# A four-layer graph network on one core: last tiles in packed words, and one copy per bank in the sums of the first build

### What does this kernel compute?

```
counts[s, d]      = number of edges from node s to node d            (for the three attentions)
weights_in[s, d]  = sum of edge_weight over these edges              (a_in  = segment_sum(feat_in[src] * iw, dst))
weights_out[d, s] = sum of edge_weight_n2 over these edges           (a_out = segment_sum(feat_out[dst] * ow, src))
```

### What was edited?

Three edits, in both builds.

The last tile numbers (below 2048) of two pairs of buckets share a word, eleven bits each, and only the second bucket of each pair is kept, since only that one is waited for. 625 words become LASTS = 156, and the load for four turns takes two words and not eight. A shift and a mask take out the number. VectorE makes the words in two operations of 156 columns in place of one of 625.

In the first build the two stagings become one tile `stage_both[lane, which, bucket, column]`, and one copy with one more dimension moves counts and weights of both buckets of a bank (two copies where the staging wraps). Some buffers move; VectorE clears the columns 125 to 255 of `diag` ahead of the first build.

The view of the records is `p t c` and not `p c t`; loads and readers are rewritten to it.

```diff
-        pay_c = view(o_b, LANES, T1 * C_REC).rearrange("p (t c) -> p c t", c=C_REC)
+        pay_c = view(o_b, LANES, T1 * C_REC).rearrange("p (t c) -> p t c", c=C_REC)
...
-        ends_i = view(o_ends + NB, 1, NB).bitcast(I32)
+        ends_i = view(o_ends + NB, 1, LASTS).bitcast(I32)
...
-        stage_in = view(o_ohw + 4 * CT_G * P, LANES, 3 * PAIRS * P).rearrange("p (b k) -> p b k", k=P)
+        o_both = o_ohw + 4 * CT_G * P
+        stage_both = view(o_both, LANES, 2 * 3 * PAIRS * P).rearrange("p (a b k) -> p a b k", a=2, k=P)
...
-                sp.dma_start(pay_c.rearrange("p c t -> p t c")[:, cut, :], vc[:, cut, :]).then_inc(s["cb_pay"], 16)
+                sp.dma_start(pay_c[:, cut, :], vc[:, cut, :]).then_inc(s["cb_pay"], 16)
...
-                for v, frm in ((v_ct, stage_c), (v_in, stage_in)):
-                    act.dma_start(v[:, blk, to], frm[:, cut, :].rearrange("p b k -> p (b k)")).then_inc(st_c[g % 3], 16)
+                for a, v in enumerate((v_ct, v_in)):
+                    act.dma_start(v[:, blk, to], stage_both[:, a, cut, :].rearrange("p b k -> p (b k)"))\
+                        .then_inc(st_c[g % 3], 16)
...
-                    if m % 4 == 0:
-                        _, last_tile = nc.values_load_multi_w_load_instructions(ends_[0:1, a:min(a + 8, NB)],
+                    if m % 4 == 0 and m // 2 < LASTS:
+                        _, last_tile = nc.values_load_multi_w_load_instructions(ends_[0:1, m // 2:m // 2 + 2],
                                                                                 [mybir.EngineType.Activation])
...
-                    act.wait_ge(mm, last_tile[z - 1 - 8 * (m // 4)] & (2048 - 1) if z < NB else 1 + T1)
+                    act.wait_ge(mm, (last_tile[m // 2 % 2] >> (11 * (m % 2))) & (2048 - 1) if z < NB else 1 + T1)
...
-                        for to, c, width in parts:
-                            last = A(to[:, u:v, :], sums[:, b:b + v - u, c:c + width], ACT.Copy)
+                        parts = to.shape[1]
+                        frm = sums[:, b:b + v - u, 0:parts * width].rearrange("p b (a k) -> p a b k", a=parts)
+                        last = A(to[:, :, u:v, :], frm, ACT.Copy)
...
-                    link(V.tensor_scalar(ends_i, ends_b[0:1, :], 1.0, None, ALU.add))
+                    two = tjunk[0:1, 0:LASTS]
+                    link(V.scalar_tensor_tensor(two, ends_b[0:1, 3:NB:4], 2048.0, ends_b[0:1, 1:NB - 1:4],
+                                                ALU.mult, ALU.add))
+                    link(V.tensor_scalar(ends_i, two, 2049.0, None, ALU.add))
...
+            V.memset(diag[:, P:], 0.0)
...
-                return records[:, n, bass.ds(at, CT_G)].unsqueeze(2).to_broadcast([LANES, CT_G, width])
+                return records[:, at:at + CT_G, n].unsqueeze(2).to_broadcast([LANES, CT_G, width])
```

More of the change, by code:

```diff
@@ L92 @@
 GE_C = TG * SLOTS
+LASTS = NB // 4
+assert 4 * LASTS + 1 == NB and T1 < 2048
 S2_G = -(-EC // TG)
@@ L153, in gnn_kernel @@
         d_ab = dram("dst_terms", (2 * HEADS * NT, P))
-        d_last = dram("last_tiles", (1, NB), I32)
+        d_last = dram("last_tiles", (1, LASTS), I32)
         t_x1, t_rows = dram("table_x1", (N, D)), dram("rows_x1", (N, D))
@@ L248, in gnn_kernel @@
         o_stage = o_oh_b + 2 * CT_G * LANES
-        stage_c = view(o_stage, LANES, 3 * PAIRS * P).rearrange("p (b k) -> p b k", k=P)
         o_tab = o_wt + 5 * D + 4 * G3
-        assert o_stage + 3 * PAIRS * P <= o_tab
+        assert o_stage + CT_G * LANES <= o_tab
         tables = view(o_tab, 1, TAB).bitcast(I32)
@@ L255, in gnn_kernel @@
         ends_b = view(o_ends, LANES, NB)
-        ends_i = view(o_ends + NB, 1, NB).bitcast(I32)
[L257 to L261, removed]
+        ends_i = view(o_ends + NB, 1, LASTS).bitcast(I32)
+        tnum = view(o_ends + NB + LASTS, LANES, 12)
+        tcol = view(o_ends + NB + LASTS + 12, LANES, 3 * 12).rearrange("p (n t) -> p n t", n=3)
+        tword = view(o_ends + NB + LASTS + 48, LANES, 4).bitcast(I32)
+        tint = view(o_ends + NB + LASTS + 52, LANES, 12).bitcast(I32).rearrange("p (g j) -> p g j", j=TG)
+        o_diag = o_ends + NB + LASTS + 64
         diag = view(o_diag, LANES, HALF)
@@ L269, in gnn_kernel @@
         o_ohw = o_diag + HALF
-        stage_in = view(o_ohw + 4 * CT_G * P, LANES, 3 * PAIRS * P).rearrange("p (b k) -> p b k", k=P)
-        o_ohs_2 = o_ohw + 4 * CT_G * P + 3 * PAIRS * P
-        assert o_ohs_2 + CT_G * LANES <= o_rec
+        o_both = o_ohw + 4 * CT_G * P
+        stage_both = view(o_both, LANES, 2 * 3 * PAIRS * P).rearrange("p (a b k) -> p a b k", a=2, k=P)
+        assert o_both + 2 * 3 * PAIRS * P <= o_rec
         o_ohw_2 = o_b + 2 * NT * EVEN
@@ L276, in gnn_kernel @@
         ohs = [view(o_, LANES, CT_G * LANES).rearrange("p (j k) -> p j k", j=CT_G)
-               for o_ in (o_oh_b, o_oh_b + CT_G * LANES, o_ohs_2)]
+               for o_ in (o_oh_b, o_oh_b + CT_G * LANES, o_stage)]
         ohw = [view(o_, LANES, 2 * CT_G * P).rearrange("p (j a k) -> p j a k", j=CT_G, a=2)
@@ L313, in gnn_kernel @@
         o_free = o_x + NT * D
-        pay_w = view(o_r1, LANES, T1 * C_REC).rearrange("p (t c) -> p c t", c=C_REC)
-        ends_w = view(o_r1 + T1 * C_REC, 1, NB).bitcast(I32)
-        assert T1 * C_REC + NB <= NT * D
+        pay_w = view(o_r1, LANES, T1 * C_REC).rearrange("p (t c) -> p t c", c=C_REC)
+        ends_w = view(o_r1 + T1 * C_REC, 1, LASTS).bitcast(I32)
+        assert T1 * C_REC + LASTS <= NT * D
         tables_w = view(o_oh + 2 * F_T * P, 1, TAB).bitcast(I32)
@@ L852, in _ @@
                 cut = slice(n * (T1 // 12), (n + 1) * (T1 // 12))
-                sp.dma_start(pay_w.rearrange("p c t -> p t c")[:, cut, :], vc[:, cut, :]).then_inc(s["cb_pay"], 16)
+                sp.dma_start(pay_w[:, cut, :], vc[:, cut, :]).then_inc(s["cb_pay"], 16)
             sp.dma_start(tables_w, d_tab).then_inc(s["tab_in"], 16)
@@ L1130, in store_weights, with sums_out @@
                               stage_out[:, PAIRS * (g % 3):PAIRS * (g % 3 + 1), :]).then_inc(st_w[g % 3], 16)
-            def sums_out(ends_, mm, taken, stored_on, each, begin, store, parts):
+            def sums_out(ends_, mm, taken, stored_on, each, begin, store, to, width):
                 twos, stored = -(-NB // 2), 0
@@ L1165, in _ @@
             sums_out(ends_i, s["cb_mm"], s["cb_ev"], st_c, 2, begin_counts, store_counts,
-                     ((stage_c, 0, P), (stage_in, P, P)))
+                     stage_both, P)
             for h in range(HEADS - 1):
@@ L1257, in _ @@
             sums_out(ends_w, s["wb_mm"], s["wb_ev"], st_w, 1, begin_weights, store_weights,
-                     ((stage_out, 0, LANES),))
+                     stage_out.unsqueeze(1), LANES)
             def agg(it, sl):
@@ L2216, in _ @@
                 last = V.tensor_copy(psall[:, weights_at(n):weights_at(n) + width],
-                                     pay_c[:, C_W, CT_G * n:CT_G * n + width])
+                                     pay_c[:, CT_G * n:CT_G * n + width, C_W])
             link(last)
@@ L2369, in weighed @@
                     width = CT_G * min(W_RUN, W_STEPS - n)
-                    link(V.tensor_copy(run_w[:, 0:width], pay_w[:, C_OW, CT_G * n:CT_G * n + width]))
+                    link(V.tensor_copy(run_w[:, 0:width], pay_w[:, CT_G * n:CT_G * n + width, C_OW]))
                 dve.wait_ge(s["wb_oh"], 3 * n + 1)
```

### What did one profiled run look like?

The page is one execution under the profiler, slowest core; times in us unless marked ns, Lnnn a source line. Parts: engine busy times, 40 slices in busy tenths (PEclk is TensorE's granted clock), DMA queues, the critical chain, the costliest instruction groups (busy, mean ns, idle before and its releaser), DMA issues.

```text
span 6416.1 us, 81704 instructions
## 1 busy us (share of the span) xinstructions
PE 4762.6 (74%) x22785; PEld 3316.3 (52%) x22785; DVE 4611.4 (72%) x5600; ACT 2179.6 (34%) x4314; POOL 2889.5 (45%) x3112
## 2 busy tenths in 40 slices
PE   8627999975888833477774767777778999974648
PEld 4316888864777733233332656666656555451213
DVE  9896775436877779899997888888885000159796
ACT  5624433423555233355552222222206000133223
POOL 0077777777777777740000777777740000000000
PEclk9758999988999955699996888888888999967777
DMA  9993444437888799832233666666641444126573
GB/s 246 274 252 87 141 137 138 140 109 240 291 287 289 243 343 328 264 115 71 71 74 104 219 210 219 219 218 219 215 117 48 143 154 149 44 79 219 173 229 125
DMA packets 695977, 1161.88 MB, mean 181 GB/s; under 512 B 268057, under 2 KB 483586, under 8 KB 681701
## 3 DMA queue, kind: packets, MB, share of 16 engines
q1 hardware_dynamic: 327403, 534.90, 28.9%
q0 software_dynamic: 134656, 328.87, 16.5%
q10 hardware_dynamic: 233594, 293.96, 13.2%
HBM read 672.47 MB, written 484.93 MB: 180 GB/s over the span
## 4 chain that ended last, share of the span: by engine, by line
DVE 31%; PE 28%; POOL 18%; issue 12%; DMA 6%; ACTq 2%; ACT 1%; SPq 1%; DVEq 0%; POOLq 0%
POOL slots_by_block_pair L961 13%; PE psall L1701 8%; PE psall L1550 8%; DVE arena L2280 6%; DVE arena L2290 6%; DVE arena L2251 6%; DMA arena<-table_x,arena 4%; POOL arena L994 4%; PE psall L1634 3%; DVE arena L2344 3%; DVE arena L2507 3%; ACTq L1140 1%; DVE arena L1925 1%; POOL idle L963 1%; DMA arena<-counts 1%
## 5 line engine op out<-in xcount | busy, mean ns | idle before, releaser
L994 POOL DMA_INDIRECT arena<-table_x,arena x856 | 953.0, 1113 | 986.8 <-DMA arena<-slots_by_src 711.0
L961 POOL DMA_INDIRECT slots_by_block_pair<-arena x806 | 830.8, 1031 | 557.8 <-DVE arena L2036 292.9
L1611 PE MATMUL psall<-arena 128*65 128x313 f32 (+1 forms) x2800 | 868.9, 453 | 261.2 <-DVE arena L2290 261.2
L983 POOL DMA_INDIRECT slots_by_src<-arena,pos_s x806 | 845.0, 1048 | 253.7 <-issue 236.1
L1634 PE MATMUL psall<-arena 128*125 128x256 f32 x1712 | 577.3, 510 | 348.4 <-DVE arena L2344 348.4
L1151 ACT ACTIVATE arena<-psall 128x250 f32<-128x250 f32 (+2 forms) x1002 | 327.5, 368 | 1436.9 <-PE psall L1646 1043.6
L1550 PE MATMUL psall<-arena 128*128 128x250 f32 x2880 | 649.6, 385 | 173.3 <-DVE arena L2231 86.0
L1517 PE MATMUL psall<-shared_w,arena 128*128 128x256 f32 x3264 | 749.9, 383 | 1.7 <-DVE arena L2185 1.7
L1611 PEld LDWEIGHTS psall<-arena 128*65 128x65 f32 (+1 forms) x2800 | 337.8, 130 | 791.3 <-DVE arena L2290 403.0
L1550 PEld LDWEIGHTS psall<-arena 128*128 128x128 f32 x2880 | 551.6, 194 | 271.7 <-issue 205.5
L1634 PEld LDWEIGHTS psall<-arena 128*125 128x125 f32 x1712 | 438.0, 262 | 464.6 <-DVE arena L2344 368.4
(11 more groups left out here) (329 smaller groups left out, 6990.5 us busy)
## 6 DMA issues: line engine op xcount, KB each, us to landing
arena<-slots_by_src SPq DMA_DIRECT2D x107, 1040.0 KB
filters<-arena ACTq DMA_DIRECT2D x204, 520.0 KB, 2.7
arena<-filters POOLq DMA_DIRECT2D x202, 520.0 KB
slots_by_src<-shared_on SPq DMA_DIRECT2D x8, 9230.0 KB, 78.8
weights_out<-arena ACTq DMA_DIRECT2D x125, 320.0 KB, 3.0
arena<-counts SPq DMA_DIRECT2D x50, 781.5 KB, 4.4
counts<-arena ACTq DMA_DIRECT2D x125, 312.5 KB
weights_in<-arena ACTq DMA_DIRECT2D x125, 312.5 KB
```

The source lines that it names most:

```text
L961: G.indirect_dma_start(slots_c, bass.IndirectOffsetOnAxis(ap=pos_c[:, j, q:q + 1], axis=0), rec_c[:, c, :], None).then_inc(s["scattered_c" ...
L983: G.indirect_dma_start(slots_s, bass.IndirectOffsetOnAxis(ap=pos_s[:, c:c + 1], axis=0), ring_s[:, g % SLOTS, c % TG, :], None).then_inc(r ...
L994: G.indirect_dma_start(hg[:, f % 2, j, :], None, t_x1, bass.IndirectOffsetOnAxis(ap=pay_s[:, f % 2, j, S_IDX:S_IDX + 1].bitcast(I32), axis ...
L1611: last = MM(ps[gat_bank(n, wn, h_, c)][0:F + 1, 0:z - a], rows, g["e1"][:, q % g["RE"], a:z], start=(b == 0), stop=(b == NT - 1))
```

### What were the times without the change?

| | us |
|---|---|
| median of 3 runs | 6438.76 |
| lowest and highest run | 6433.24, 6445.83 |
| the profiled execution | 6418.97 |
| its span (first to last instruction of the program) | 6416.1 |

### What was expected?

ScalarE's register loads stalling TensorE were taken to bound the first build. Gains of 60.2 (waits) and 26.9 us (after-effects), less 14 for TensorE's own loads, made 74: 6345 profiled, 6365 as median, range 6330 to 6405.

### What happened to the run time?

Faster: a run takes 1.3% less time than it did.

The changed kernel takes **6352.22 us** (median of 4 runs, 6347.44 to 6356.89) against 6441.73 for the kernel before (4 runs, 6433.24 to 6445.83): ratio 0.9871, 95% interval 0.9859 to 0.9882, so 89.5 us or 1.3% less. The forecast was 6365, with a range of 6330 to 6405.

A forecast was written before the change was run, and what follows sets the result against it.

The forecast's parts named there:

- The bound: First build, 737 us: 126 us lost, mainly by TensorE waiting for bank clearings behind ScalarE's eight-word register load.
- Clearings, -60.2: First build: all 60.2 us of TensorE's waits for ScalarE's clearing of a bank would go.
- Anything under 2.65 removes all stalls by this load: First build: ScalarE's register load may take 2.65 us behind stores, 3.5 without, before TensorE has to wait.
- TensorE's own loads are late next: First build: TensorE's 12-word loads would stall all 34 times instead of 25, their waits growing from 26.6 to 36.2 us.
- After-effects, 38.8 to 16.2: First build: TensorE's extra busy time, from passes at the lower clock after some stalls, would fall from 38.8 to 16.2 us.
- The load itself, 0.9 us (0.5 to 1.1): First build: ScalarE's two-word load would take 0.9 us, at 0.26 to 0.56 us a word, against a median of 3.20.
- The rule on a load's price: A skill page's floor of about 0.6 us per register load, against the change; the prediction sided with about 0.2 per register.
- One copy per bank, records' order, `diag`, second build: nothing: These parts would gain nothing: 3 us of copies hidden, 0.2 us at most for the clearing, second-build loads unnoticed.
- Later stages keep the gain: After the first build: GpSimd's scatter by source would run under later stages, so the 74 us stay, with 10 us of doubt.
- (a): Rival, chance 0.10: TensorE's first-build loads get cheaper too, gaining from 100 up to all 126 us, 6313 to 6339.
- (c): Rival, chance 0.06: ScalarE's load gets no shorter, its cost being stores on the way to memory or a fixed part; 6436.
- (d): Rival, chance 0.04: the joined copy runs well below one column per cycle, making it slower; 6505 at 1.8 us a copy.

The follow-up runs named there:

- e1: Kernel before, its last tiles moved three words up so that 8-word loads start at a multiple of 32 bytes; 6352.32 us, ratio 0.9879.
- e2: Kernel before with the packed last-tile words alone, two copies per bank and the records as before; 6346.17 us, ratio 0.9870.
- e4: Changed kernel, its packed words moved three words up so that 2-word loads start at a multiple of 8 bytes; 6347.36 us, ratio 0.9877.
- e11: Kernel before, its last tiles moved seven words up, to a multiple of 16 bytes and not of 32; 6349.65 us, one run.
- e9: Kernel before, its last tiles moved one word up, to a multiple of 8 bytes and not of 16; 6422.23 us, one run.
- e12: Kernel before, the second build's last tiles moved one word up, to a multiple of 4 bytes only; 6425.15 us, one run.
- e13: As e1, with TensorE's first-build table also moved one word up, to a multiple of 4 bytes only; 6490.44 us, one run.
- e5: Changed kernel storing one partition of 128 of the weights, zeros filled in earlier, halving first-build store traffic; first build 627.8 us, only that read.

### Why was the prediction right, and where it was not?

- **The bound.** Right. The first build's loss was TensorE waiting for a bank, behind ScalarE's register load. With the load shortened in any of five ways (the change, e1, e2, e4, e11) the waits for clearings fall from 60.2 us to between 3.7 and 6.0; where it stays long they stay too, 55.9 us in e9 and 63.8 in e12.
- **Clearings, -60.2.** Measured -55.2. The term was 5 us too large: six short waits and one remained. "Anything under 2.65 removes all stalls by this load" was nearly true; the longest load is 2.44. ScalarE's load still has 1.4% of the chain, where none was forecast.
- **"TensorE's own loads are late next", +9.6.** This is the term that was mis-sized. They did become what is late next, but their waits were 21.2 us in 28 pieces, not 36.2 in 34. Both factors of the scaling fail. First the count: the prediction took 25 of 34 loads to stall and the others to lie "inside a stall by ScalarE", so that all would count once those were gone. In the trace of the kernel before, 25 of the 35 loads ahead of the tail are followed by a listed wait, and none of the other ten lay in a clearing wait; eight of them took 1.05 us or less and were over in time, and two of 2.1 us fell into passes at the lower clock. In the changed kernel it is 26 of 35. Then the length: a wait was 1.06 us and is 0.80 behind these loads, though the loads that stalled are as long as before (1.79 us in the mean, now 1.73). What grew is the part of a load that TensorE's passes cover, from 0.72 us to 0.93. The loads and the passes around two of them in the changed kernel:

```profile
L1541 PEldq TENSOR_LOAD <-arena x1: 1700/1700/1700, 1694.0 to 1694.0; - x1
...
L1541 PEldq TENSOR_LOAD <-arena x1: 2274/2274/2274, 1824.0 to 1824.0; - x1
```

```profile
1680.65 46.37 PE L1553 MATMUL psall<-arena 128*128 128x250 f32 x216 [1.22 <-issue]
...
1823.58 1.11 PE L1553 MATMUL psall<-arena 128*128 128x250 f32 x4 [1.26 <-ACT psall L1112]
1826.62 46.50 PE L1553 MATMUL psall<-arena 128*128 128x250 f32 x216 [1.93 <-issue]
```

The load of 1.70 us in the midst of a long row cost nothing; the one of 2.27 us right behind a clearing wait cost 1.93, so 0.34 of it was covered. In the three kernels with many clearing waits (before, e9, e12) the waits on the sequencer sum to 26.0 to 26.6 us, in the five with few (the change, e1, e2, e4, e11) to 17.8 to 22.9. In each of these eight, the loads that stalled within 2.2 us behind a clearing wait had 0.43 to 0.61 us covered in the mean, and the others 0.74 to 1.03. A likely reading is that just after a stall TensorE's sequencer has less handed over, so a load shows more of its length; no run changed that by itself. So ScalarE's stalls made TensorE's own waits longer, and did not hide them.
- **After-effects, 38.8 to 16.2.** Measured 15.5 (626.2 less 610.7), close to the forecast in part by luck. The reason given, passes at the lower clock after some stalls, is half of it: 94 passes that follow each other after 0.42 us and not 0.21 (granted clock 0.50 to 0.53 in the stretches looked at) make 19.9 of the 38.8 us. The rest goes with every pause: the last pass ahead of each of 66 pauses shows its whole 0.38 us and not 0.21 (10.9 us), and the second pass behind a pause and some others start after 0.31 us (10.0 us). In the changed kernel the three are 3.8 us (18 passes), 5.6 and 5.7. The passes at the lower clock fell to a fifth, the pauses to half; one factor for both came out right in the sum.
- **The load itself, 0.9 us (0.5 to 1.1).** Measured 0.50 least, 1.24 median, 2.44 longest. Two words at 0.26 are the 0.5 that the undisturbed load takes; the median lies above the range by the stores' stretch. "Every row grows with the words" holds at either kind of start, at 0.07 or at some 0.25 us a word. Why the first build's table pays the higher price the text left at "may be why", and that was the start. Had it been followed, the forecast would have been the same but the lesson another: the words are dear only from the bad start, which the change keeps, and moving them does as much as packing them.
- **The rule on a load's price.** The floor of about 0.6 us for a register load (the Trainium skill, "DMA: Bandwidth & Descriptors", section "Latency and other measured facts") is not what the runs show: four words took 0.33 us and two 0.50. "The trace sides with the second" (0.2 us per register, the Trainium skill, "Runtime: NRT & Kernel Launch", section "Instruction fetch mechanics") is near only for the loads off 16 bytes, 0.22 us a word for e9's fastest and 0.26 for e13's; from a start on 16 bytes it is 0.07. That page speaks of registers that the runtime loads from device memory; these words come from SBUF.
- **One copy per bank, records' order, `diag`, second build: nothing.** Right. The copy takes 0.588 us in the mean; e2, without it, is as fast. The second build took 1317.8 us against 1314.0, and the nine leading lines of its chain have no load of ScalarE either way, nor have they in e12, where the load takes 2.37 us.
- **Later stages keep the gain.** Right. GpSimd's scatter by source ran on to 2902 and not 2812, under the attention, whose length stayed at 733 us (first to last L2280, now L2287).
- **The total.** The first build came out 10.3 us better than the 74 forecast: 15.0 by the sequencer's waits and 0.7 by the after-effects, less 5.0 by the clearings (10.7, so it closes to half a us). The medians differ by 89.5 us; forecast from 6438.76, the time was 12.8 too high.
- **The rivals.** Of (a) about 10 us of its 52 came, from better covered and not from cheaper loads. (c) fell, but its first half, that stores hold a load up, is borne out by e5. (d) fell with the copy at 0.59 us.

### What carries over to other kernels?

Before packing, splitting or hiding a load into registers, look at where its first word stands: on this chip, in this kernel, a start that is not a multiple of 16 bytes costs three times as much (eight words) or nearly four times (twelve). Fix it only on an engine whose stream is on the chain; the same fault in the second build, 140 us of ScalarE's time, cost nothing. When one engine's stall is taken away, its other stalls need not grow in proportion; they may even shrink, as TensorE's own did here. Look up which of them really lay in the stall.

### What did the runs show that was not expected?

**The step at 16 bytes.** Register loads, least time, with no neighbour named:

| words | start a multiple of 16 bytes | only of 8 or 4 |
|---|---|---|
| 2 (ScalarE) | 0.49 | 0.49 |
| 4 (TensorE) | 0.33 | |
| 8 (ScalarE) | 0.55 (e1, e11) | 1.77 (e9), 1.75 (before) |
| 12 (TensorE) | 0.85 | 3.16 (e13) |

Two words cost 0.49 to 0.50 us in all the starts that were run, also where a pair begins on 16 bytes, and more than four words do on another engine. One reading fits all rows: whole groups of four words from a start on 16 bytes are fetched as one, all other words singly. Then four, eight and twelve words are 1, 2 and 3 fetches (0.33, 0.55, 0.85), and two words are 2 fetches as eight aligned ones are; eight and twelve off 16 bytes are 8 and 12 (1.75, 3.16). That is an estimate of 0.22 to 0.33 us a fetch from these rows. It was not tested: no run loads one or three words, or four from a bad start.

**TensorE's pace before the first scatter.** The 22 us of the table's first line are in TensorE's passes for the counting of edges, the same instructions in both kernels. Their rows between 220 and 260 us (ns least/median/most), before and then after:

```profile
L1408 PE MATMUL psall<-later,idnh x41: 379/389/634, 219.8 to 259.0; 128*128 128x512 f16 x41
```

```profile
L1411 PE MATMUL psall<-later,idnh x32: 607/620/634, 219.7 to 259.7; 128*128 128x512 f16 x32
```

From about 180 to 259 us the passes of 512 columns took 0.39 us in the profiled execution of before, and 0.62 in that of after. Up to 180 us both had 0.62. Of the twelve profiled executions one more (e13's) has this piece at the faster pace, with a first scatter at 303.3 us; the other ten begin it at 323.5 to 326.5, e9 and e12 among them, whose code there is that of before. So it belongs to the execution and not to the change. The granted clock does not tell the two apart: from 180 to 220 us it was 1.00 in both. What sets the pace was not tried.
